# Three single-pass products of rounded parts for every plain float32 product of both expert stages

### What is the reference?

```python
    def _L0_ffn_ref(x, router_w, router_b, w1, w2):      # 8 experts, w1 256 x 1024, w2 1024 x 256
        logits = x @ router_w + router_b
        probs = jax.nn.softmax(logits, axis=-1)
        top_v, top_i = jax.lax.top_k(probs, TOP_K)        # TOP_K = 2
        gates = jnp.sum(jax.nn.one_hot(top_i, E + 1, dtype=x.dtype) * top_v[..., None], axis=-2)
        h = jax.nn.gelu(jnp.einsum('btd,edf->ebtf', x, w1), approximate=False)
        y = jnp.einsum('ebtf,efd->ebtd', h, w2)
        out = jnp.einsum('bte,ebtd->btd', gates[..., :E], y) + gates[..., E:] * x
...
    def _L1_ffn_ref(x, Wg, bg, We, be):                   # 8 experts, We 256 x 256 each
        probs = jax.nn.softmax(x @ Wg + bg, axis=-1)
        idx = jnp.argmax(probs, axis=-1)
        p = jnp.take_along_axis(probs, idx[..., None], axis=-1)[..., 0]
        e_idx = idx % We.shape[0]
        h = jax.nn.relu(jnp.einsum('bsd,edf->besf', x, We) + be[None, :, None, :])
        onehot = jax.nn.one_hot(e_idx, We.shape[0], dtype=x.dtype)
        out = jnp.einsum('besf,bse->bsf', h, onehot) * p[..., None]
...
    x = x + _L0_ffn_ref(_layernorm(x, axis=-1), ...)
    x = x + _L1_ffn_ref(_layernorm(x, axis=-1), ...)
```

### Which lines change?

Each operand of the expert products is split into a high part, rounded to F32R, and a rest (the value less its high part, also F32R). A plain product becomes three single-pass products of such parts, high x high, high x rest and rest x high, all added into the same bank. ScalarE makes the high parts: of a tile's rows out of the bank of transposes, of both weight matrices, and of the hidden values by a second gelu into an F32R buffer. VectorE makes the rests by a subtraction. In the last stage the weights of the experts are split once, by ScalarE and GpSimd at the start of the second cross attention, and a batch's rows by ScalarE and VectorE. The products with the routing weights and the biases stay plain. Buffers are placed anew to hold the parts; the memsets of the second attention's padded buffers now wait for the end of the first expert stage. The F32R views are laid over the same memory by further allocations; hunks that only place buffers or name semaphores are left out.

```diff
--- before.py
+++ after.py
@@ -151,6 +151,12 @@
         C0_ROUNDED = 3 * KC * KEYS + KC * 2 * INNER
         with nc.sbuf_tensor("c0_rounded", [128, C0_ROUNDED], F32R) as c0_rounded:
             pass
+        F0_SIZES = [2 * (KC * F0 + FC * D)] * 2 + [2 * FC * TILE, 2 * FC * TILE + 4 * KC * TILE]
+        with nc.sbuf_tensor("f0_w_low", [128, F0_SIZES[0]], F32R) as f0_w_low, \
+                nc.sbuf_tensor("f0_w_high", [128, F0_SIZES[1]], F32R) as f0_w_high, \
+                nc.sbuf_tensor("f0_h_low", [128, F0_SIZES[2]], F32R) as f0_h_low, \
+                nc.sbuf_tensor("f0_h_high", [128, F0_SIZES[3]], F32R) as f0_h_high:
+            pass
         ctx.enter_context(nc.sbuf_tensor("arena_kept", [128, ARENA], F32))
 
         def carver(tensor, size):
...
@@ -205,9 +214,18 @@
         t(128, 2 * KC * L)
         ATTENTION = 16785
 
+        t = carver(arena, ARENA)
         f0_w1, f0_w2 = [t(128, KC, F0) for _ in two], [t(128, FC, D) for _ in two]
-        f0_in, f0_inT = [t(128, 2, W) for _ in range(4)], [t(128, KC, TILE) for _ in two]
-        f0_hT, f0_y = [t(128, FC, TILE) for _ in two], [t(128, 2, D) for _ in two]
+        t(128, 2 * (KC * F0 + FC * D))
+        f0_hT = [t(128, FC, TILE) for _ in two]
+        t(128, 2 * FC * TILE + 4 * KC * TILE)
+        low, high, h_low, h_high = (carver(ap, size) for ap, size in
+                                    zip((f0_w_low, f0_w_high, f0_h_low, f0_h_high), F0_SIZES))
+        f0_w1_lo, f0_w2_lo = [low(128, KC, F0) for _ in two], [low(128, FC, D) for _ in two]
+        f0_w1_hi, f0_w2_hi = [high(128, KC, F0) for _ in two], [high(128, FC, D) for _ in two]
+        f0_hT_lo, f0_hT_hi = [h_low(128, FC, TILE) for _ in two], [h_high(128, FC, TILE) for _ in two]
+        f0_inT_hi, f0_inT_lo = [h_high(128, KC, TILE) for _ in two], [h_high(128, KC, TILE) for _ in two]
+        f0_in, f0_y = [t(128, 2, W) for _ in range(4)], [t(128, 2, D) for _ in two]
         f0_expert, f0_start = t(1, TILES).bitcast(I32), t(1, TILES).bitcast(I32)
 
 
...
@@ -636,6 +671,8 @@
             gp.wait_ge(constants_set, 1)
 
             def attention(first, norms):
+                if first:
+                    gp.wait_ge(f0_y_ready, TILES)
                 for s in two:
                     for padded in (at_qk[s], at_v[s]):
                         gp.memset(padded, 0.0).then_inc(pads_zeroed, 1)
@@ -779,10 +816,21 @@
                     gp.wait_ge(*ready("at_x", s, 2 * HALF - 1))
                 for padded in c1_vn:
                     gp.memset(padded, 0.0).then_inc(pads_zeroed, 1)
-                with gp.Fori(0, HALF) as n:
+
+                def deviation(s, n):
+                    gp.wait_ge(*ready("c1_stats", s, n))
+                    gp.tensor_tensor(c1_rs, c1_mv[:, 1:2], power[0:L, 0:1], ALU.pow).then_inc(sems["c1_rstd"][s], 1)
+
+                for s in two:
+                    deviation(s, 0)
+                for pair in range(E1 // 2):
+                    cols = slice(pair * 2 * D, (pair + 1) * 2 * D)
+                    gp.wait_ge(f1_we_cast, pair + 1)
+                    gp.tensor_tensor(f1_we_lo[:, :, cols], f1_we[:, :, cols], f1_we_hi[:, :, cols].bitcast(F32), ALU.subtract)\
+                        .then_inc(f1_we_split, 1)
+                with gp.Fori(1, HALF) as n:
                     for s in two:
-                        gp.wait_ge(*ready("c1_stats", s, n))
-                        gp.tensor_tensor(c1_rs, c1_mv[:, 1:2], power[0:L, 0:1], ALU.pow).then_inc(sems["c1_rstd"][s], 1)
+                        deviation(s, n)
 
             def experts():
                 with gp.Fori(0, HALF) as n:
@@ -1185,7 +1233,25 @@
                 unrolled_cycles(cross0_cycle)
 
             def ffn():
-                for t in range(TILES):
+                def low_weights(t, kind, low, whole, high):
+                    s = t % 2
+                    v.wait_ge(f0_high, f0_split(kind, t))
+                    v.tensor_tensor(low[s].rearrange("p c n -> p (c n)"), whole[s].rearrange("p c n -> p (c n)"),
+                                    high[s].rearrange("p c n -> p (c n)").bitcast(F32), ALU.subtract).then_inc(f0_low, 1)
+
+                def low_rows(t):
+                    v.wait_ge(f0_high, f0_split("rows", t))
+                    v.tensor_tensor(f0_inT_lo[t % 2].rearrange("p c k -> p (c k)"), bank[4][:, :],
+                                    f0_inT_hi[t % 2].rearrange("p c k -> p (c k)").bitcast(F32), ALU.subtract)\
+                        .then_inc(f0_low, 1)
+
+                def low_hidden(t, j):
+                    fs = slice(2 * j, 2 * j + 2)
+                    v.wait_ge(f0_high, f0_split("hidden", t, j))
+                    v.tensor_tensor(f0_hT_lo[t % 2][:, fs, :], f0_hT[t % 2][:, fs, :], f0_hT_hi[t % 2][:, fs, :].bitcast(F32),
+                                    ALU.subtract).then_inc(f0_low, 1)
+
+                def gated(t):
                     s = t % 2
                     v.wait_ge(f0_y_psum, t + 1)
                     if t >= 2:
@@ -1194,6 +1260,22 @@
                         ins = v.tensor_scalar(f0_y[s][:, half, :], bank[5 + s][:, half * D:(half + 1) * D],
                                               f0_in[t % 4][:, half, D:D + 1], None, ALU.mult)
                     ins.then_inc(f0_y_ready, 1)
+
+                low_rows(0)
+                low_weights(0, "w1", f0_w1_lo, f0_w1, f0_w1_hi)
+                for t in range(TILES):
+                    low_hidden(t, 0)
+                    if t + 1 < TILES:
+                        low_weights(t + 1, "w1", f0_w1_lo, f0_w1, f0_w1_hi)
+                    low_hidden(t, 1)
+                    low_hidden(t, 2)
+                    if t + 1 < TILES:
+                        low_rows(t + 1)
+                    low_hidden(t, 3)
+                    if t:
+                        gated(t - 1)
+                    low_weights(t, "w2", f0_w2_lo, f0_w2, f0_w2_hi)
+                gated(TILES - 1)
 
             def relative_bias():
                 v.wait_ge(relbias_psum, 1)
@@ -1335,6 +1417,14 @@
                     if part == 6:
                         v.tensor_scalar(f1_hot[s], f1_class[s], f1_rank[s], None, ALU.is_equal).then_inc(route, 1)
 
+                def split(coming):
+
+                    s, n = coming
+                    v.wait_ge(*ready("f1_xT_hi", s, n))
+                    v.tensor_tensor(f1_xT_lo[s].rearrange("p c k -> p (c k)"), bank[4][:, 0:KC * L],
+                                    f1_xT_hi[s].rearrange("p c k -> p (c k)").bitcast(F32), ALU.subtract)\
+                        .then_inc(sems["f1_xT_split"][s], 1)
+
                 def choose(now, e):
 
                     s, n = now
...
@@ -1527,20 +1619,35 @@
 
             def ffn():
 
-                def transposed(t):
+                def high_rows(t):
                     act.wait_ge(f0_inT_psum, t + 1)
-                    act.copy(f0_inT[t % 2], bank[4][:, :].rearrange("p (c k) -> p c k", c=KC)).then_inc(f0_inT_ready, 1)
-
-                transposed(0)
+                    act.copy(f0_inT_hi[t % 2], bank[4][:, :].rearrange("p (c k) -> p c k", c=KC)).then_inc(f0_high, 1)
+
+                def high_weights(t, loaded_one, high, whole):
+                    s = t % 2
+                    act.wait_ge(loaded_one[s], 16 * (t // 2 + 1))
+                    act.copy(high[s].rearrange("p c n -> p (c n)"), whole[s].rearrange("p c n -> p (c n)")).then_inc(f0_high, 1)
+
+                def hidden(t, j):
+                    act.wait_ge(f0_h_psum, FC // 2 * t + j + 1)
+                    src = bank[j][:, :].rearrange("p (f k) -> p f k", f=2)
+                    act.activation(f0_hT[t % 2][:, 2 * j:2 * j + 2, :], src, ACT.Gelu)
+                    act.activation(f0_hT_hi[t % 2][:, 2 * j:2 * j + 2, :], src, ACT.Gelu).then_inc(f0_high, 1)
+
+                high_rows(0)
+                high_weights(0, f0_w1_loaded, f0_w1_hi, f0_w1)
                 for t in range(TILES):
                     if t >= 2:
                         act.wait_ge(f0_y_psum, t - 1)
-                    for j in range(FC // 2):
-                        act.wait_ge(f0_h_psum, FC // 2 * t + j + 1)
-                        act.activation(f0_hT[t % 2][:, 2 * j:2 * j + 2, :],
-                                       bank[j][:, :].rearrange("p (f k) -> p f k", f=2), ACT.Gelu).then_inc(f0_h_ready, 1)
+                    hidden(t, 0)
                     if t + 1 < TILES:
-                        transposed(t + 1)
+                        high_weights(t + 1, f0_w1_loaded, f0_w1_hi, f0_w1)
+                    hidden(t, 1)
+                    hidden(t, 2)
+                    if t + 1 < TILES:
+                        high_rows(t + 1)
+                    hidden(t, 3)
+                    high_weights(t, f0_w2_loaded, f0_w2_hi, f0_w2)
 
             def cross1_cycle(now, done, coming, later):
                 for u in range(C1_UNITS):
@@ -1575,6 +1682,10 @@
             def cross1():
                 for s in two:
```

(72 more changed lines are left out.)

### What did one profiled run look like?

One profiled execution on the slowest core, in us unless ns is written; L12 is line 12 of the kernel. 1 busy time (PEld: TensorE's weight loads), 2 busy tenths in 40 slices (PEclk: granted clock), 3 DMA queues, 4 the chain that ended last, 5 costly groups with the idle time before them and its releaser, 6 DMA issues.

```text
span 2302.6 us, 44898 instructions
## 1 busy us (share of the span) xinstructions
PE 2078.0 (90%) x14664; PEld 1445.9 (63%) x14664; DVE 1337.4 (58%) x4395; ACT 1229.9 (53%) x4287; POOL 774.8 (34%) x711
## 2 busy tenths in 40 slices
PE   5885899999999999999994999996887999999898
PEld 3554677777777777777763888883554555555343
DVE  4676455666666667666563000005996666666676
ACT  4775655555555555555541211113775888888111
POOL 2333754555555555555521122223443000000000
PEclk9997999999999999999997999997998999999899
DMA  9930000000000000000003786642000000000000
GB/s 217 187 63 1 8 9 9 13 13 13 9 13 12 13 13 13 13 10 8 5 5 122 228 248 183 183 137 42 1 0 21 21 17 17 20 13 1 7 12 13
DMA packets 93915, 111.28 MB, mean 48 GB/s; under 512 B 10205, under 2 KB 86594, under 8 KB 93506
## 3 DMA queue, kind: packets, MB, share of 16 engines
q1 hardware_dynamic: 86178, 100.11, 16.2%
q0 software_dynamic: 7584, 9.21, 2.2%
HBM read 94.83 MB, written 31.12 MB: 55 GB/s over the span
## 4 chain that ended last, share of the span: by engine, by line
PE 64%; issue 19%; ACT 7%; DVE 6%; POOL 2%; DMA 1%; SPq 0%; DVEq 0%; ACTq 0%; POOLq 0%
PE bank L1756 18%; PE bank L1619 10%; PE bank L1916 6%; PE bank L1929 6%; PE bank L1782 6%; ACT arena L1408 5%; PE bank L1873 5%; PE bank L2061 5%; PE bank L1768 2%; DVE arena L837 2%; PE bank L1809 1%; PE bank L1632 1%; PE bank L2083 1%; ACT arena L1441 1%; POOL arena L709 0%
## 5 line engine op out<-in xcount | busy, mean ns | idle before, releaser
L1619 PE MATMUL bank<-ident,arena 112*122 112x112 f32 (+6 forms) x2884 | 382.9, 269 | 129.6 <-ACT arena L1434 28.0
L1619 PEld LDWEIGHTS bank<-ident,arena 112*122 112x122 f32 (+6 forms) x2884 | 314.8, 141 | 236.7 <-issue 109.2
L1467 ACT ACTIVATE arena<-arena 112x488 f32<-112x488 f32 x256 | 180.4, 705 | 370.1 <-DVE arena L1110 370.0
L709 POOL TENSOR_TENSOR arena<-arena,power 122x8 f32<-122x8 f32 (+1 forms) x160 | 263.0, 1644 | 109.9 <-DVE arena L1135 108.2
L1756 PE MATMUL bank<-c_rounded 128*122 128x512 f32 x768 | 291.2, 409 | 7.4 <-DVE X L1156 7.3
L1561 ACT ACTIVATE arena<-bank,arena 125x112 f32<-125x112 f32 x768 | 262.8, 373 | 61.2 <-DVE arena L1268 58.3
L1110 DVE CUSTOM_DVE_ANT_0 arena<-bank,arena 112x488 f32<-112x488 f32 x256 | 169.9, 664 | 160.1 <-PE bank L1782 150.6
L1142 DVE COPY arena<-bank 122x448 f32<-122x448 f32 x256 | 159.9, 625 | 149.3 <-PE bank L1619 147.3
L1408 ACT ACTIVATE arena<-arena 112x112 f32<-112x112 f32 x512 | 192.6, 381 | 61.2 <-DVE arena L837 61.2
L656 POOL TENSOR_TENSOR arena<-arena 112x448 f32<-112x448 f32 x128 | 120.6, 943 | 230.8 <-DVE arena L845 230.7
L1194 DVE TENSOR_SCALAR arena<-bank,arena 128x256 f32<-128x256 f32 x42 | 18.4, 481 | 299.2 <-PE bank L1929 299.2
(11 more groups left out here) (218 smaller groups left out, 4039.0 us busy)
## 6 DMA issues: line engine op xcount, KB each, us to landing
arena<-in_L_ffn_w SPq DMA_DIRECT2D x42, 1024.0 KB, 5.5
sorted_rows<-const_blank_rows SPq DMA_DIRECT2D x1, 16254.0 KB, 98.0
arena<-in_ctx SPq DMA_DIRECT2D x32, 375.0 KB
arena<-sorted_rows SPq DMA_DIRECT2D x21, 258.0 KB, 4.4
weights<-in_L_xattn_Wkv SPq DMA_DIRECT2D x1, 2048.0 KB, 13.2
weights<-in_L_ffn_We SPq DMA_DIRECT2D x2, 1024.0 KB
X<-in_x SPq DMA_DIRECT2D x1, 1792.0 KB, 10.1
token_sums<-X SPq DMA_DIRECT2D x1, 1792.0 KB, 10.4
```

The lines of the kernel that those rows point to most:

```text
L709: gp.tensor_tensor(c0_unit_rs[i][0:rows, :], c0_ms[i][0:rows, :], power[0:rows, 0:8], ALU.pow)\
L1467: act.activation(c0_P[h % 2], c0_P[h % 2], ACT.Exp, bias=c0_neg[s][:, h:h + 1], scale=-1.0, accum_out=c0_sum[s][:, h:h + 1]).then_inc(sems ...
L1619: return pe.transpose(dst, src, ident[0:rows, 0:rows])
```

### What were the times without the change?

| | |
|---|---|
| time, median of 3 runs | 2305.75 us (2304.75 to 2306.51) |
| the profiled execution's own time, and its span | 2304.46 us, 2302.6 us |
| TensorE matmuls (PE) | 2078.0 us busy, 90% of the span |
| TensorE weight loads (PEld, overlap PE) | 1445.9 us, 63% |
| VectorE (DVE) | 1337.4 us, 58% |
| ScalarE (ACT) | 1229.9 us, 53% |
| GpSimd (POOL) | 774.8 us, 34% |
| chain that ended last | PE 64%, issue 19%, ACT 7%, DVE 6% |
| first expert stage, by its TensorE instructions | from 1257.8 us to about 1560 us |
| last expert stage | the last 155 us or so |
| granted TensorE clock | 0.97 of full speed, mean of the span |

### Faster or slower?

The kernel now needs 1.7% less time.

The changed kernel took 2266.78 us, median of 4 runs (2261.73 to 2270.65), beside 2306.13 us of the kernel before on the same chip: ratio 0.9828, 95% interval 0.9816 to 0.9841, so 39 us less. The profiled execution spans 2262.4 us (before 2302.6).

A forecast was written before the change was run, and what follows sets the result against it. TensorE was taken to bound the first expert stage, with VectorE and ScalarE only waiting for it. 2305.75 - 36 (its tiles) + 8 (exposed splits) - 6 (last stage) + 4 (casts) = 2276 us, range 2240 to 2335.

The forecast's parts named there:

- the price of a product: First expert stage: a single-pass product of 256 columns costs 0.13 us, 1.7 us less for each of 21 tiles, minus 36 us.
- the last stage: Last expert stage: products fall from 6.9 to 5.6 us a batch, but VectorE's choosing leaves little room; minus 6 us.
- strongest danger: First expert stage: short loads and streams overlap less, 0.17 us apart, 16.3 us a tile, kernel 2356 us; chance of slower 0.20.
- Splits off the path: First expert stage: ScalarE and VectorE need some 10 us each in a tile, under 12.9, so splitting delays nothing.
- the splits of the first and the last tile: First expert stage: the first tile's weight split and that of the last tile's second weights are exposed, plus 8 us together.
- The weights' casts: Ahead of the second cross attention: casts of the last stage's weights cost plus 4 us.

### Why was the prediction right, and where its terms were off?

I forecast 2276 us, 30 us less, and the kernel took 2266.8, 39 less. The direction and the place were right: TensorE limited the first expert stage, and the price of a product there made the result. Two of the terms had a wrong reason, the price of a product and the last stage, and one cost was missing.

**The main cause.** A plain float32 product of 256 columns is two instructions of 0.216 us, 0.43 us in all; three single-pass ones are 3 x 0.120 = 0.36 us. Over 32 products and 21 tiles that is 49 us; a tile fell from 14.29 to 11.95 us. It is shown by a run with all buffers, splits and waits of the changed kernel and only the first stage's products plain: it took 2307.3 us, ratio 1.0008, for 2266.8. The products alone are worth 41 us. The page "FP8 and Floating Point Precision" of the Trainium skill, section TensorE Precision Notes, says that true float32 goes through the array in four passes; the trace comes near it, with 0.43 us for a product whose single-pass form takes 0.120, a ratio of 3.6.

**The price of a single-pass product.** I took 0.13 us, because the weight load would stand in the open, and minus 36 us for the stage's tiles; they gave 49, so the term was mis-sized by 13 us. The price is 0.120: 96 products take 11.5 us for my 12.5, which is 20 us over the tiles. I had also put the plain products of a tile at 14.2 us, where they take 13.85, and that hid 7 of them. My 0.13 came from a group's mean: 0.128 us between products, out of the query projections of the second cross attention, eight instructions in 1.19 us on average. The first of these groups of eight lasted 1.89 us at a granted clock of 0.50; a later one, at 1.00, reads, in the timeline of the kernel before:

```profile
1790.08 1.04 PE L1972 MATMUL bank<-arena,weights 128*128 128x112 f32 x8
```

With 0.28 us for the last, that is 0.109 apart, and it gives no sign of weight loads in the open. Streaming alone, which I had put at 0.11 to 0.12 us, was the price. The forecast also held as its strongest danger that loads of 0.19 us would not overlap with so short streams, 0.17 us apart and 2356 us in all. They overlap: each load lasts 0.19 us in the changed kernel too, and products follow each other every 0.120 us.

**Splits off the path, and their ends.** I gave ScalarE and VectorE some 10 us of a tile each; over ten unbroken tiles they were busy 8.3 and 8.5 us of 11.95, and TensorE waited for neither. I charged 8 us for the splits of the first and the last tile. TensorE waited 4.8 us for the first tile's and 1.7 for the second's, where the kernel before waited 0.8 us each, and 3.2 us for the last one's: 8.1 us more. I left out the second tile, and that the clock would fall behind the last wait: at a granted clock of 0.81 (1520 to 1525 us) the last half tile took 7.53 us for 5.76. The run that made all splits for plain products took 0.39%, 9 us, more than the one with neither in the first stage, so the term held as a sum.

**Missed: the additions of rows in memory.** The forecast asked of VectorE and ScalarE whether they keep up with a tile of 12.9 us, not of the chain of additions into `token_sums`. With tiles of 11.95 us one addition, 12.8 to 13.8 us while other weights load, became the slower of the two, and TensorE waited 3.7 us for row loads (6.4 us in the runs with only the first stage changed and with the moved subtractions). With those loads moved nine tiles later the waits moved with them, and came to 8.9 us. The splits have a part in it too. An addition is issued by GpSimd in two halves, and beside VectorE's subtractions an issue takes longer (shortest, median, longest in ns, first the kernel before, then the changed one):

```profile
L766 POOL DMA_INDIRECT token_sums<-arena x42: 1550/1552/1617, 1283.9 to 1563.2; - x42
L803 POOL DMA_INDIRECT token_sums<-arena x42: 1549/3312/3558, 1285.0 to 1528.3; - x42
```

With plain products and all splits the median is 3349 ns, with the first stage unchanged 1552, so the splits make the difference and not the products. At 14.29 us a tile the additions still kept up, and no row load came late. How much of the 3.7 us is owed to it, no run separates.

**The last stage.** I gave it minus 6 us, since VectorE would limit it; it gave about 17 (9.58 to 8.46 us a batch, 16 batches). The path was wrong: in the kernel before, the chain of waits ran through TensorE for 8.9 of the 9.58 us of a batch, so shorter products counted until VectorE's part showed. The products gave 2.7 us a batch, and 1.1 of it came through. VectorE is 89% busy now, but TensorE still has 6.2 of the 8.46 us, so VectorE alone does not limit the stage. It stood idle 26.0 us before its choosing in 140 us, and now 7.0 in 124. I knew of 2.1 us of such waits a batch and took only 0.4 of them.

**The weights' casts.** I charged 4 us for them ahead of the second cross attention. The cost was 8.8 us and came from elsewhere: ScalarE's casts held nobody, but GpSimd's four subtractions held one VectorE normalisation for 8.44 us instead of 0.41, and TensorE 8.2 us with it. With the subtractions on VectorE the instruction is back at 0.41 us and the kernel takes 2259.6 us, 7 less. The page "SBUF — State Buffer" of the Trainium skill, section Who interferes with whom, says that GpSimd and VectorE share a pair of ports under an exclusive lock, which a scalar operation of VectorE in a two-port mode needs, and that the later one is fully blocked for the whole instruction of the other; the trace agrees that it is blocked, with 8.44 us for 0.41, but here it was blocked through all four instructions and ended 0.14 us after the last (1753.95 + 9.24 and 1754.89 + 8.44).

Two errors of 11 to 13 us on the good side (the product, the last stage) met three on the other, 5 us for the held normalisation beyond my 4, about 4 us for the additions, and about 6 us in the ends of the first stage and the 2.7 us of the second self-attention. That the sum came within 10 us of the time is in part luck.

**What stays open.** The second self-attention took 2.7 us more in the profiled run. In its last 33 us the granted clock was 0.78, 0.89 in the 30 us that answer to them before, and the last output projection took 2.06 us for 1.13. From the last gate of the first expert stage to GpSimd's first memset behind the second self-attention six profiled runs took 210.7 to 213.4 us, and one with the first expert stage unchanged took 212.5. Whether the change has a part in it was not separated.

### What carries over to other kernels?

Where plain float32 products limit a stage and the other engines have room, three single-pass products of rounded parts are worth trying; here they paid at 256 and at 512 columns. Price one from an unbroken run in the timeline at full clock, not from the mean of a group. When a stage gets shorter, list every chain that runs once per tile, memory additions and their buffers too, and compare each with the new tile. Keep long GpSimd work over on-chip buffers away from short VectorE operations that stand on the path; the work that GpSimd took 9.24 us for took VectorE 4.62, and in a gap of VectorE it lengthened nothing (the second cross attention took 321.9 us, 322.7 before the change).

### What did the runs show of the hardware?

- Single-pass products of 256 columns with a 128x128 weight load for each ran 0.120 us apart, though each load is recorded with 0.19 us: one load begins before the last has ended.
- One VectorE operation of 0.41 us lasted 8.44 us across four queued GpSimd subtractions of 2.3 us, in the changed kernel and again with only the last stage changed. It did not get in between two of them. With those subtractions gone or moved to VectorE it lasted 0.41 us.
- The other way round, GpSimd's issue of a row addition lasted up to 3.56 us for 1.55 beside VectorE's subtractions: the mean went from 1553 to 2827 ns in the changed kernel. In the timeline of the changed kernel:

```profile
1372.47 2.28 DVE L1239 TENSOR_TENSOR f_w_low<-arena,f_w_high 128x2048 fp32r<-128x2048 f32 x1
...
1372.83 3.35 POOL L803 DMA_INDIRECT token_sums<-arena  x1 [7.84 <-DVE arena L1260]
```

The subtraction ended at 1374.75, the issue 1.43 us later, about the time that it takes alone.
